# Adjacency chunks loaded as 16 transfers over 128 partitions, and four smaller changes of order and engine

## The chip, the cores and the metric

The kernel runs on one core of a Trainium2 chip. The metric is device time in microseconds (us): 2998.48 us is the median of three runs of the kernel before. A profile is of one execution of its own.

## The reference

Two graph layers over N = 8192 nodes of 128 features, with one dense 8192 x 8192 adjacency matrix `adj` in float32 (256 MB), each followed by a residual and a layer norm. Cut to what is computed:

```python
messages = x @ W_msg + b_msg
logits = (messages @ W_q) @ (messages @ W_k).T / sqrt(128) + gate_bias
aggregated = (sigmoid(logits) * adj * adj) @ messages
u = relu(concat([x, aggregated], 1) @ W_upd + b_upd)
x1 = layernorm(x + layernorm(u) * ln_gamma + ln_beta)
dinv = rsqrt(sum(adj + I, axis=-1))
h = ((adj + I) * dinv[:, None] * dinv[None, :]) @ x1
out = layernorm(x1 + relu(h @ W + b))
```

The first layer needs every tile of `adj` beside its logits; the second needs all of `adj` again with `y = dinv * x1`, which is known for a group of rows only when the first layer has finished with them.

## The kernel before

**Tiles.** Nodes are cut in 8 column groups of 1,024 (`CW`, `NC`) and 16 row blocks of 512 (`RB`). A *chunk* is one block by one group, 512 x 1,024, 2 MB. It lies in SBUF as `nat[128, 16, 256]`: the 1,024 columns are cut in four (`A`) blocks of 256, one for each 32 partitions, and the 512 rows in 16 (`C`) of 32. VectorE turns it with 32 x 32 transposes into four tiles `adjT` of 128 x 1,024 (ring of 8, line 898).

**Steps.** The program is a list of steps worked through by all engines in the same order, tied with semaphores. There are 8 ranges of 64 gate steps (512), and then a tail. A gate step takes one tile: TensorE computes its logits (line 750, six matmuls of 128 x 512, two PSUM buffers `lg`), ScalarE squares the tile into `sq` (557) and takes the sigmoid (561), VectorE multiplies both (905), GpSimd adds the tile to the degrees (428 to 433), TensorE adds `sq` times the messages to `acc` (765). In the step loop TensorE does `logits(step + 1)`, then the hops of the step, then `aggregate(step)`.

**Hops.** The second layer's product, tile by tile. Four tiles of one block and group are a *visit*, accumulated in one bank of `hop_ps` and added to `sT` (917). Half of the tiles go as one float32 matmul pair (790), half split in a high and a low part (`adj_hi` by ScalarE 568, `adj_lo` by GpSimd 437; matmuls 797). Where `y` of the group is already known when the gate step needs the chunk, the hop uses the same tile (224 tiles, "fused"); the others need the chunk loaded once more (72 chunks, `nat_h`, against 128 in `nat_g`). `Plan.add_range` says in which steps they are done: from slot `HOP_SLOT` = 6 of a range on, and 8 visits are kept for the tail.

**Loads.** Both streams of chunks have two buffers. When the last tile of a chunk is turned, the chunk after next of the stream is loaded: `load_chunk` issues one transfer of 512 KB for each block of 32 partitions, blocks 0 and 1 from SyncE (SP) and 2 and 3 from ScalarE (ACT) (`next_chunk`). The first two hop chunks of a range are loaded whole by ACT at step 17 (`first_chunks`). Both queues feed the same 16 DMA engines. Line 266 is the transfer in both.

**Between ranges** a chain of small work ends a group of 1,024 rows (`MID` gives each link its step in the next range): degrees, update, relu, transpose to rows, statistics on VectorE (`moments`), square root on ScalarE (`deviation1`, 2), reciprocal and `nmr` on VectorE (`inverse`), norm on ScalarE (`norm1`, 2), gamma, beta and residual on GpSimd, then `y`. `FIN` does the same for the eight groups of the output at the end.

Of the kernel before, what the change touches and what calls it, by code (L numbers as in the profile page):

```python
# [6 lines left out]
F32R = mybir.dt.float32r  # L7
ALU = mybir.AluOpType
# [3 lines left out]
BLK = 32  # L12
A = P // BLK
# [41 lines left out]
class Visit:  # L55
    block: int
    col: int
    first_hop: int
    last_hop: int = -1
    fused: bool = False  # L60


class Plan:
    def __init__(self):
        self.tiles, self.gates, self.hops, self.splits, self.visits = [], [], [], [], []
        self.hops_of, self.tiles_of = [], []
        self.chunks = ([], [])
        self.chunk_range = []
        self.kept = []
        for rg in range(NC):  # L70
            self.add_range(rg)
        self.tail = len(self.hops_of)
        self.add_tail()

# [11 lines left out]
    def hop(self, t, step, fused):  # L86
        if t.v == 0:
            self.visits.append(Visit(t.block, t.col, len(self.hops), fused=fused))
        t.hop, t.visit = len(self.hops), len(self.visits) - 1
# [5 lines left out]
        self.visits[-1].last_hop = t.hop  # L95

    def add_range(self, rg):
        todo = [(b, rg - 1) for b in range(2 * rg)]
        back = todo[2 * rg - (KEPT_BACK - len(self.kept)):] if rg == NC - 1 else []
        todo = todo[:len(todo) - len(back)]  # L100
        for q in range(SLOTS):
            col, own = (rg + q // 2) % NC, 2 * rg + q % 2
            fused = col < rg
            now = 0
            if q >= HOP_SLOT and todo:
                ahead = sum((rg + p // 2) % NC < rg for p in range(q, SLOTS))
                now = max(0, min(len(todo), 2 - fused, -(-(len(todo) + ahead) // (SLOTS - q)) - fused))
            units = [(b, v) for b, c in todo[:now] for v in range(V)] + [(own, v) for v in range(V) if fused]
            todo = todo[now:]
            mine = []  # L110
            for v in range(V):
                step = len(self.hops_of)
                self.hops_of.append([])
                self.tiles_of.append([])
                t = self.tile(own, col, v, False, step)
                t.gate = len(self.gates)
                self.gates.append(t)
                mine.append(t)
                for b, w in units[len(units) * v // V:len(units) * (v + 1) // V]:
                    if fused and b == own:  # L120
                        self.hop(mine[w], step, True)
                    else:
                        self.hop(self.tile(b, rg - 1, w, True, step), step, False)
        self.kept += todo + back

    def add_tail(self):
# [3 lines left out]
        for n in range(0, len(units), 2):  # L130
# [3 lines left out]
            for b, col, v in units[n:n + 2]:  # L134
                self.hop(self.tile(b, col, v, True, step), step, False)
# [5 lines left out]
def build(nc, x, adj, W_msg, b_msg, W_q, W_k, gate_bias, W_upd, b_upd, ln_gamma, ln_beta, W1, b1, out):  # L141
# [14 lines left out]
    with ctx:  # L156
# [29 lines left out]
        degs, root, sd, rstd, nmr = (sb(n, [P, KT]) for n in ("degs", "root", "sd", "rstd", "nmr"))  # L186
        stats = sb("stats", [P, KT, 6])
# [12 lines left out]
        def mid_tiles(c):  # L200
# [23 lines left out]
        acc0_out, acc1_out, deg_ps, deg_rd, upd_ps, relu_rd, rows_ps, var1, sd1, inv1, n_rd, beta_rd, gam_rd, n2_rd = sems(  # L224
            "acc0_out", "acc1_out", "deg_ps", "deg_rd", "upd_ps", "relu_rd", "rows_ps", "var1", "sd1", "inv1", "n_rd",
            "beta_rd", "gam_rd", "n2_rd")
        var2, sd2, inv2, x1_rd, y_rd, yhi_rd, ylo_rd, yt_ps, yt_added, chain = sems(
            "var2", "sd2", "inv2", "x1_rd", "y_rd", "yhi_rd", "ylo_rd", "yt_ps", "yt_added", "chain")
        z_ps, z_rd, zb_rd, zr_rd, var3, sd3, inv3, o_rd = sems(
            "z_ps", "z_rd", "zb_rd", "zr_rd", "var3", "sd3", "inv3", "o_rd")  # L230
# [50 lines left out]
        def visits_before(step):  # L281
            return sum(len(h) and sum(t.v == 0 for t in h) for h in plan.hops_of[:step])
# [9 lines left out]
        late = [n for n, w in enumerate(visits) if w.first_hop >= hops_before(plan.tail) and w.col < NC - 2]  # L292

        def y_of(t):
# [3 lines left out]
            if t.gate < 0 and t.visit in late:  # L298
                return (len(fused_loads) - 1) % 2
# [10 lines left out]
        def _(sp):  # L310
# [94 lines left out]
        def _(pool):  # L405
# [38 lines left out]

            def affine(c):
                rows, res = mid_tiles(c)[3], mid_tiles(c)[2]
                pool.wait_ge(n_rd, c + 1)
# [629 lines left out]
```

## Time and profile before

| | us |
|---|---|
| median of 3 runs | 2998.48 (2998.05 to 3000.09) |
| the profiled execution, device time | 2996.48 |
| its span, first to last instruction | 2994.4 |
| TensorE busy | 2635.8 (88%) |
| GpSimd busy | 1991.5 (67%) |
| VectorE busy | 1728.8 (58%) |
| ScalarE busy | 1516.8 (51%) |

PE is TensorE's matmuls and PEld its weight loads, DVE is VectorE, ACT ScalarE, POOL GpSimd, SP SyncE; a name with q behind it (SPq, ACTq) is the queue's own instruction, here a DMA issue. L266 is line 266. A busy share is an average over the span: what holds the kernel up is read from the waits. A wait for several semaphores is put down to the one that came last.

### The profile page before, as it was taken

Reading aid. Unit: us, or ns where it says so; the run is one execution under the profiler, and the core shown is the slowest. Engines: PE = TensorE matmul, PEld = TensorE weight load, DVE = VectorE, ACT = ScalarE, POOL = GpSimd, SP = SyncE. Lnnn points to the kernel's source line nnn. Section 1 sums busy time; section 2 is a strip of 40 time slices with the busy share of each in tenths; the row PEclk is TensorE's granted clock in tenths of the full one; section 3 lists DMA queues with packets and bytes.
Section 4 is the critical chain, followed back from the end, with each engine's and each line's share of the span. In section 5 each row is a group of like instructions: output and inputs, shape, how many; then the busy total and the mean of one; then the engine's idle time right before and its main releaser. Section 6 shows DMA issues by size and latency. Waiting matters only on the chain.

```text
span 2994.4 us, 25977 instructions
## 1 busy us (share of the span) xinstructions
PE 2635.8 (88%) x8326; PEld 1587.0 (53%) x8326; DVE 1728.8 (58%) x1929; ACT 1516.8 (51%) x1729; POOL 1991.5 (67%) x1321
## 2 busy tenths in 40 slices
PE   7888969987998799969998799987999879997765
PEld 4555535554565466536664466644666546664443
DVE  5555647665656575547555466654665546656454
ACT  4555645564456455545456454464454644443233
POOL 4666548675776578748877577665777767775443
PEclk9999989998999899979999899998999989999887
DMA  9888978979887897879777787786877677849994
GB/s 223 211 211 224 211 193 190 203 188 204 196 190 184 227 235 157 192 181 271 179 183 181 201 226 209 173 196 169 225 207 188 168 189 211 228 112 217 200 198 105
DMA packets 494686, 588.28 MB, mean 196 GB/s; under 512 B 18387, under 2 KB 453334, under 8 KB 494550
## 3 DMA queue, kind: packets, MB, share of 16 engines
q10 hardware_dynamic: 254144, 327.45, 43.5%
q1 hardware_dynamic: 240406, 259.17, 36.7%
q8 instruction: 66, 1.08, 0.2%
q14 instruction: 70, 0.57, 0.1%
HBM read 548.54 MB, written 38.01 MB: 196 GB/s over the span
## 4 chain that ended last, share of the span: by engine, by line
PE 64%; DMA 11%; issue 6%; POOL 6%; ACT 5%; DVE 4%; ACTq 3%; SPq 1%; DVEq 0%; POOLq 0%
PE acc L765 23%; PE lg L750 18%; PE hop_ps L790 12%; PE hop_ps L797 10%; DMA nat_g<-in_adj 5%; DMA nat_h<-in_adj 4%; ACTq L266 3%; DMA nat_h<-in_x 2%; POOL degp L433 2%; POOL degp L431 2%; POOL adj_lo L437 1%; DVE sq L905 1%; DVE adjT L898 1%; ACT lg L561 1%; ACT nat_h L589 1%
## 5 line engine op out<-in xcount | busy, mean ns | idle before, releaser
L765 PE MATMUL acc<-sq,m_sb 128*128 128x512 f32 x2048 | 1022.5, 624 | 192.1 <-DVE sq L905 192.0
L905 DVE TENSOR_TENSOR sq<-lg,sq 128x1024 f32<-128x1024 f32 x512 | 621.5, 1214 | 752.7 <-ACT lg L561 752.4
L750 PE MATMUL lg<-q_sb,k_sb 128*128 128x512 f32 x3072 | 1027.3, 471 | 2.4 <-issue 2.4
L561 ACT ACTIVATE lg<-lg,gb_col 128x1024 f32<-128x1024 f32 x512 | 556.4, 1087 | 916.4 <-PE lg L750 809.7
L437 POOL TENSOR_TENSOR adj_lo<-adjT,adj_hi 128x1024 fp32r<-128x1024 f32 x256 | 609.3, 2381 | 581.0 <-ACT adj_hi L568 580.7
L898 DVE STREAM_TRANSPOSE adjT<-nat_g 128x1024 f32<-128x1024 f32 x512 | 623.7, 1226 | 318.3 <-DMA nat_g<-in_adj 182.2
L750 PEld LDWEIGHTS lg<-q_sb,k_sb 128*128 128x128 f32 x3072 | 597.7, 195 | 357.9 <-issue 244.1
L431 POOL TENSOR_TENSOR degp<-degp,adjT 128x512 f32<-128x512 f32 x496 | 635.0, 1280 | 105.6 <-DVE adjT L898 70.8
L765 PEld LDWEIGHTS acc<-sq,m_sb 128*128 128x128 f32 x2048 | 397.2, 198 | 548.3 <-issue 315.0
L433 POOL TENSOR_TENSOR degp<-degp,adjT 128x512 f32<-128x512 f32 x496 | 634.4, 1279 | 38.9
L557 ACT ACTIVATE sq<-adjT 128x1024 f32<-128x1024 f32 x512 | 537.9, 1051 | 69.9 <-DVE adjT L898 64.3
L790 PE MATMUL hop_ps<-adjT,y_f 128*128 128x512 f32 x1024 | 496.8, 609 | 17.5 <-issue 12.4
L797 PE MATMUL hop_ps<-adj_hi,y_s 128*128 128x512 f32 x1024 | 438.7, 469 | 28.6 <-POOL adj_lo L437 28.6
L568 ACT ACTIVATE adj_hi<-adjT 128x1024 fp32r<-128x1024 f32 x256 | 269.3, 1055 | 322.9 <-DVE adjT L898 190.0
L898 DVE STREAM_TRANSPOSE adjT<-nat_h 128x1024 f32<-128x1024 f32 x288 | 345.8, 1220 | 108.5 <-DMA nat_h<-in_adj 108.5
L790 PEld LDWEIGHTS hop_ps<-adjT,y_f 128*128 128x128 f32 x1024 | 198.7, 196 | 168.6 <-issue 148.6
L797 PEld LDWEIGHTS hop_ps<-adj_hi,y_s 128*128 128x128 f32 x1024 | 194.9, 190 | 121.0 <-POOL adj_lo L437 44.0
L797 PE MATMUL hop_ps<-adj_lo,y_s 128*128 128x512 f32 x512 | 201.6, 394 | 0.0
L797 PEld LDWEIGHTS hop_ps<-adj_lo,y_s 128*128 128x128 f32 x512 | 98.0, 191 | 56.6 <-issue 42.3
L917 DVE TENSOR_TENSOR sT<-hop_ps,sT 128x512 f32<-128x512 f32 x114 | 77.7, 681 | 39.9 <-PE hop_ps L797 39.8
L417 POOL TENSOR_TENSOR nat_h<-nat_h 128x1024 fp32r<-128x1024 f32 x7 | 16.6, 2374 | 81.3 <-ACT nat_h L544 81.3
L839 PE MATMUL lg<-w,sT 128*128 128x128 f32 x128 | 27.7, 404 | 47.3 <-DVE sT L917 35.2
(95 smaller groups left out, 685.9 us busy)
## 6 DMA issues: line engine op xcount, KB each, us to landing
nat_g<-in_adj SPq DMA_DIRECT2D x260, 512.0 KB, 8.9
nat_g<-in_adj ACTq DMA_DIRECT2D x252, 512.0 KB, 7.1
nat_h<-in_adj ACTq DMA_DIRECT2D x172, 512.0 KB, 9.2
nat_h<-in_adj SPq DMA_DIRECT2D x116, 512.0 KB, 7.8
k_sb<-k_split ACTq DMA_DIRECT2D x56, 1024.0 KB, 8.7
m_sb<-messages ACTq DMA_DIRECT2D x56, 512.0 KB, 6.2
y_s<-y_split SPq DMA_DIRECT2D x21, 512.0 KB, 10.5
k_split<-k_sb SPq DMA_DIRECT2D x8, 1024.0 KB, 5.4
```

The lines of the kernel that those rows point to most:

```text
L431: nc.gpsimd.tensor_tensor(to, to, first, ALU.add).then_inc(deg_done, 1)
L433: nc.gpsimd.tensor_tensor(to, to, second, ALU.add).then_inc(deg_done, 1)
L437: nc.gpsimd.tensor_tensor(adj_lo[t.split % SPLIT][:, :], adjT[t.n % RING][:, :], adj_hi[t.split % SPLIT][:, :].bitcast(F32), ALU.subtract) ...
L557: nc.scalar.activation(sq[g % SQR][:, :], adjT[t.n % RING][:, :], ACT.Square).then_inc(squared, 1)
L561: nc.scalar.activation(lg[g % 2][:, :], lg[g % 2][:, :], ACT.Sigmoid, bias=gb_col[:, :], scale=float(D) ** -0.5).then_inc(probs, 1)
L568: nc.scalar.activation(adj_hi[t.split % SPLIT][:, :], adjT[t.n % RING][:, :], ACT.Copy).then_inc(hi_done, 1)
L750: last = nc.tensor.matmul(lg[g % 2][:, bank(slot)], k_sb[j % 2][:, kp, tile_at(2 * t.v + slot)], q_sb[:, qp, bank(h)], start=(kp == 0 and ...
L765: last = nc.tensor.matmul(acc[:, bank(h)], m_sb[j % 2][:, tile_at(2 * t.v + slot)], sq[g % SQR][:, bank(slot)], start=(at in (0, V) and sl ...
L790: last = nc.tensor.matmul(to, y_f[n][:, tile_at(t.v + slot)], adjT[t.n % RING][:, bank(slot)], start=(t.v == 0 and slot == 0), stop=False)
L797: last = nc.tensor.matmul(to, y_s[n][:, yp, tile_at(t.v - 1 + slot)], half[:, bank(slot)], start=False, stop=(t.v == V - 1 and slot == 1 a ...
L898: nc.vector.transpose(adjT[t.n % RING][:, :].rearrange("p (k c s) -> p k c s", k=2, s=BLK), nat[t.chunk % 2][:, :, 2 * t.v * BLK:(2 * t.v ...
L905: nc.vector.tensor_tensor(sq[g % SQR][:, :], lg[g % 2][:, :], sq[g % SQR][:, :], ALU.mult).then_inc(gated, 1)
```

## The change

- `load_chunk` cuts a chunk the other way: 16 transfers of 128 KB, each for 32 rows of `adj` (`nat[:, c, :]`, all 128 partitions, 1 KB each), the source walked as 4 x 32 x 256. All are issued by SP; ACT issues no chunk any more. The first two hop chunks of a range are loaded at steps 24 and 28 of it.
- TensorE does `aggregate(step - 1)` in place of `aggregate(step)`; `sq` has four buffers.
- The square roots and reciprocals of the norms and of the degrees are made on GpSimd, from an integer first guess and three Newton steps on 128 x 8, each operation waiting for the one before (`link`).
- The norms of the chain between ranges, and the scaling to `y`, are done in two halves of four instructions in steps of their own.
- Hop-only tiles are spread evenly over the steps 32 to 63 of a range, tile by tile, and 12 visits are kept for the tail (56 steps of hops in place of 48).

```diff
-SQR = 3
+SQR = 4
 LEAD = 5
-HOP_SLOT = 6
-KEPT_BACK = 8
+HOP_START = 32
+KEPT_BACK = 12
 SPLIT_V = (1, 3)
 
-MID = dict(evac0=-3, deg=0, evac1=1, deg_rd=1, cols=0, upd=3, relu=4, beta=4, rows=5, stat1=6, root1=7, inv1=8,
-           norm1=8, affine=9, stat2=11, root2=12, inv2=13, norm2=13, y=14, yhi=15, ylo=16, x1=14, keep=17, yt=20, yadd=21)
-FIN = dict(res=-4, z=1, scale=2, bias=3, stat=4, root=5, inv=6, norm=6, out=7)
+MID = dict(evac0=-3, deg=0, evac1=1, deg_rd=1, cols=0, dinv=2, upd=3, relu=4, beta=4, rows=5, stat1=6, inv1=6,
+           norm1a=8, norm1b=9, gamma=9, affine=10, stat2=12, inv2=12, norm2a=14, norm2b=15, ya=16, yb=17, x1=16,
+           yhi=18, ylo=18, keep=19, yt=20, yadd=21, first0=24, first1=28)
+HALVES = (range(KT // 2), range(KT // 2, KT))
+FIN = dict(res=-4, z=1, scale=2, bias=3, stat=4, inv=4, norm=5, out=6)
...
-        back = todo[2 * rg - (KEPT_BACK - len(self.kept)):] if rg == NC - 1 else []
+        back = todo[2 * rg - KEPT_BACK:] if rg == NC - 1 else []
         todo = todo[:len(todo) - len(back)]
-        for q in range(SLOTS):
+        self.kept += back
+        units = [(b, c, v) for b, c in todo for v in range(V)]
+        placed = 0
+        for at in range(RANGE):
+            step = len(self.hops_of)
+            self.hops_of.append([])
+            self.tiles_of.append([])
+            q, v = divmod(at, V)
             col, own = (rg + q // 2) % NC, 2 * rg + q % 2
-            fused = col < rg
-            now = 0
-            if q >= HOP_SLOT and todo:
-                ahead = sum((rg + p // 2) % NC < rg for p in range(q, SLOTS))
-                now = max(0, min(len(todo), 2 - fused, -(-(len(todo) + ahead) // (SLOTS - q)) - fused))
-            units = [(b, v) for b, c in todo[:now] for v in range(V)] + [(own, v) for v in range(V) if fused]
-            todo = todo[now:]
-            mine = []
-            for v in range(V):
-                step = len(self.hops_of)
-                self.hops_of.append([])
-                self.tiles_of.append([])
-                t = self.tile(own, col, v, False, step)
-                t.gate = len(self.gates)
-                self.gates.append(t)
-                mine.append(t)
-                for b, w in units[len(units) * v // V:len(units) * (v + 1) // V]:
-                    if fused and b == own:
-                        self.hop(mine[w], step, True)
-                    else:
-                        self.hop(self.tile(b, rg - 1, w, True, step), step, False)
-        self.kept += todo + back
+            t = self.tile(own, col, v, False, step)
+            t.gate = len(self.gates)
+            self.gates.append(t)
+            if col < rg:
+                self.hop(t, step, 0)
+            upto = len(units) * max(0, at + 1 - HOP_START) // (RANGE - HOP_START)
+            for b, c, w in units[placed:upto]:
+                self.hop(self.tile(b, c, w, True, step), step, 1 if rg + q // 2 >= NC else b % 2)
+            placed = upto
...
-        def load_chunk(eng, hop_only, n, parts=range(A)):
+        def load_chunk(eng, hop_only, n):
             block_, col = plan.chunks[hop_only][n]
             nat, came = (nat_h if hop_only else nat_g)[n % 2], (h_in if hop_only else g_in)[n % 2]
-            for a in parts:
-                src = adj[block_ * RB:(block_ + 1) * RB, col * CW + a * (CW // A):col * CW + (a + 1) * (CW // A)]
-                eng.dma_start(nat[a * BLK:(a + 1) * BLK, :, :],
-                              src.rearrange("(c s) w -> s c w", s=BLK)).then_inc(came, DMA)
+            for c in range(C):
+                src = adj[block_ * RB + c * BLK:block_ * RB + (c + 1) * BLK, col_at(col)]
+                eng.dma_start(nat[:, c, :], src.rearrange("s (a w) -> a s w", a=A)).then_inc(came, DMA)
...
-                            load_chunk(sp, t.hop_only, t.chunk + 2, (0, 1))
+                            load_chunk(sp, t.hop_only, t.chunk + 2)
...
+                for n in range(2):
+                    if (c := at_mid(f"first{n}", step)) is not None and c < NC - 1:
+                        sp.wait_ge(x1_kept, DMA * (c + 1))
+                        sp.wait_ge(y_rd, 2 * (c + 1))
+                        load_chunk(sp, True, [i for i, r in enumerate(plan.chunk_range) if r == c + 1][n])
...
+            def link(op):
+                links[0] += 1
+                op.then_inc(chain, 1)
+                pool.wait_ge(chain, links[0])
+
+            def rsqrt(dst, src, plus):
+                link(nc.gpsimd.tensor_scalar(root[:, :], src, plus, None, ALU.add))
+                link(nc.gpsimd.tensor_scalar(dst.bitcast(I32), root[:, :].bitcast(I32), -0.5, float(0x5F3759DF),
+                                             ALU.mult, ALU.add))
+                for n in range(3):
+                    link(nc.gpsimd.tensor_tensor(sd[:, :], dst, dst, ALU.mult))
+                    link(nc.gpsimd.tensor_tensor(sd[:, :], sd[:, :], root[:, :], ALU.mult))
+                    link(nc.gpsimd.tensor_scalar(sd[:, :], sd[:, :], -0.5, 1.5, ALU.mult, ALU.add))
+                    link(nc.gpsimd.tensor_tensor(dst, dst, sd[:, :], ALU.mult))
+
+            def inverse():
+                rsqrt(rstd[:, :], mv[:, :, 1], EPS)
+                link(nc.gpsimd.tensor_scalar(sd[:, :], mv[:, :, 0], -1.0, None, ALU.mult))
+                return nc.gpsimd.tensor_tensor(nmr[:, :], sd[:, :], rstd[:, :], ALU.mult)
+
+            def invert_degrees(c):
+                pool.wait_ge(deg_rd, c + 1)
+                rsqrt(dinv[:, c * KT:(c + 1) * KT], degs[:, :], 1.0)
+
+            def invert1(c):
+                pool.wait_ge(var1, c + 1)
+                pool.wait_ge(x1_rd, 2 * c)
+                inverse().then_inc(inv1, 1)
...
-            def first_chunks(c):
-                act.wait_ge(x1_kept, DMA * (c + 1))
-                act.wait_ge(yhi_rd, c + 1)
-                for i in [i for i, r in enumerate(plan.chunk_range) if r == c + 1][:2]:
-                    load_chunk(act, True, i)
-
-            def next_chunk(t):
-                n = t.chunk + 2
-                if t.v == V - 1 and n < len(plan.chunks[t.hop_only]):
-                    if not t.hop_only or plan.chunk_range[n] == plan.chunk_range[t.chunk]:
-                        act.wait_ge(turned, t.n + 1)
-                        load_chunk(act, t.hop_only, n, (2, 3))
...
-            def deviation1(c):
-                act.wait_ge(var1, c + 1)
-                act.wait_ge(deg_rd, c + 1)
-                nc.scalar.activation(root[:, :], degs[:, :], ACT.Sqrt)
-                nc.scalar.activation(sd[:, :], mv[:, :, 1], ACT.Sqrt, bias=eps_col[:, :]).then_inc(sd1, 1)
...
-            def normalise(dst, src):
-                for k in range(KT):
+            def normalise(dst, src, tiles_=range(KT)):
+                for k in tiles_:
...
-                normalise(mid_tiles(c)[3], mid_ps(c)).then_inc(n_rd, 1)
-
-            def deviation2(c):
-                act.wait_ge(var2, c + 1)
-                nc.scalar.activation(sd[:, :], mv[:, :, 1], ACT.Sqrt, bias=eps_col[:, :]).then_inc(sd2, 1)
-
-            def norm2(c):
+                normalise(mid_tiles(c)[3], mid_ps(c), HALVES[part]).then_inc(n_rd, 1)
+
+            def norm2(c, part):
                 act.wait_ge(inv2, c + 1)
-                normalise(mid_tiles(c)[4], mid_tiles(c)[3]).then_inc(x1_rd, 1)
-
-            def scale_y(c):
-                act.wait_ge(x1_rd, c + 1)
+                normalise(mid_tiles(c)[4], mid_tiles(c)[3], HALVES[part]).then_inc(x1_rd, 1)
...
-                    pe.wait_ge(added, max(0, t.visit - 1))
+                    pe.wait_ge(added, visit.before + 1)
...
-                if step < GATES:
-                    aggregate(step)
+                if 0 < step <= GATES:
+                    aggregate(step - 1)
...
-                    dve.wait_ge(came[t.chunk % 2], A * DMA * (t.chunk // 2 + 1))
+                    dve.wait_ge(came[t.chunk % 2], C * DMA * (t.chunk // 2 + 1))
...
-            def inverse():
-                links[0] += 1
-                nc.vector.reciprocal(rstd[:, :], sd[:, :]).then_inc(chain, 1)
-                dve.wait_ge(chain, links[0])
-                return nc.vector.scalar_tensor_tensor(out=nmr[:, :], in0=mv[:, :, 0], scalar=-1.0, in1=rstd[:, :],
-                                                      op0=ALU.mult, op1=ALU.mult)
...
-    nc = _bacc.Bacc("TRN2", target_bir_lowering=False, num_devices=1, dynamic_dma_scratch_size=4096)
+    nc = _bacc.Bacc("TRN2", target_bir_lowering=False, num_devices=1, dynamic_dma_scratch_size=1024)
```

On SP, in the middle of the program, a pair of chunks (one of each stream) and their neighbours; before, with 32x16x256 as what one transfer writes:

```order
L266 DMA nat_g<-in_adj 32x16x256 x2
L266 DMA nat_h<-in_adj 32x16x256 x2
L333 DMA y_f<-y_whole 128x512
L334 DMA y_s<-y_split 128x1024
L266 DMA nat_g<-in_adj 32x16x256 x2
L266 DMA nat_h<-in_adj 32x16x256 x2
```

and after:

```order
L272 DMA nat_g<-in_adj 128x1x256 x16
L272 DMA nat_h<-in_adj 128x1x256 x16
L334 DMA y_f<-y_whole 128x512
L335 DMA y_s<-y_split 128x1024
L272 DMA nat_g<-in_adj 128x1x256 x16
L272 DMA nat_h<-in_adj 128x1x256 x16
```

SP has 16 issues for a chunk where it had 2; the other 2 stood on ACT. On ACT, in a stretch of a range with hop-only tiles, around a load of `k_sb`, before:

```order
L500 DMA k_sb<-k_split 128x2x1024
L557 ACTIVATE sq<-adjT 128x1024
L568 ACTIVATE adj_hi<-adjT 128x1024
L561 ACTIVATE lg<-lg,gb_col 128x1024
L557 ACTIVATE sq<-adjT 128x1024
L568 ACTIVATE adj_hi<-adjT 128x1024
L266 DMA nat_h<-in_adj 32x16x256 x2
L561 ACTIVATE lg<-lg,gb_col 128x1024
L557 ACTIVATE sq<-adjT 128x1024
L505 DMA m_sb<-messages 128x1024
```

and after:

```order
L562 DMA k_sb<-k_split 128x2x1024
L606 ACTIVATE sq<-adjT 128x1024
L610 ACTIVATE lg<-lg,gb_col 128x1024
L606 ACTIVATE sq<-adjT 128x1024
L617 ACTIVATE adj_hi<-adjT 128x1024 x2
L610 ACTIVATE lg<-lg,gb_col 128x1024
L606 ACTIVATE sq<-adjT 128x1024
L610 ACTIVATE lg<-lg,gb_col 128x1024
L606 ACTIVATE sq<-adjT 128x1024
L567 DMA m_sb<-messages 128x1024
```

Squares, sigmoids and loads of `k_sb` and `m_sb` follow each other as they did; the chunk issue between them is gone, and `m_sb` is asked for a step later. What `aggregate(step - 1)` moves can't be seen in such rows, since the sequence logits, hops, aggregate reads the same; the product that is multiplied is the one of the step before.

## Rows read from the trace of the kernel before

**Rows 1.** The page: busy times, DMA share of forty slices (tenths), DMA packets.

```profile
PE 2635.8 (88%) x8326; PEld 1587.0 (53%) x8326; DVE 1728.8 (58%) x1929; ACT 1516.8 (51%) x1729; POOL 1991.5 (67%) x1321
...
DMA  9888978979887897879777787786877677849994
...
DMA packets 494686, 588.28 MB, mean 196 GB/s; under 512 B 18387, under 2 KB 453334, under 8 KB 494550
```

**Rows 2.** Waits, all engines: waiting group <- releaser: us, times, longest.

```profile
PE acc L765 <- DVE sq L905: 192.0, 53, 12.9
...
DVE adjT L898 <- DMA nat_g<-in_adj: 182.2, 49, 11.6
...
DVE adjT L898 <- DMA nat_h<-in_adj: 108.5, 23, 10.1
```

**Rows 3.** Timeline, 999 to 1011 us: start, duration, work, [idle before].

```profile
1006.35 1.25 DVE L898 STREAM_TRANSPOSE adjT<-nat_g 128x1024 f32<-128x1024 f32 x1 [10.98 <-DMA nat_g<-in_adj]
1007.52 1.19 DVE L905 TENSOR_TENSOR sq<-lg,sq 128x1024 f32<-128x1024 f32 x1
...
1008.76 0.50 PEld L765 LDWEIGHTS acc<-sq,m_sb 128*128 128x128 f32 x2 [6.83 <-DVE sq L905]
```

**Rows 4.** DMA, 1017 to 1020 us: packets, and queue: packets, MB, share.

```profile
DMA packets 668, 0.67 MB, mean 223 GB/s; under 512 B 16, under 2 KB 668, under 8 KB 668
...
q10 hardware_dynamic: 668, 0.67, 110.6%
```

**Rows 5.** DMA, 2039 to 2042 us.

```profile
DMA packets 1053, 1.05 MB, mean 349 GB/s; under 512 B 32, under 2 KB 1053, under 8 KB 1053
...
q10 hardware_dynamic: 527, 0.52, 55.9%
q1 hardware_dynamic: 526, 0.52, 54.6%
```

**Rows 6.** DMA, 31 to 34 us.

```profile
DMA packets 274, 1.04 MB, mean 347 GB/s; under 512 B 17, under 2 KB 21, under 8 KB 274
...
q1 hardware_dynamic: 274, 1.04, 102.5%
```

**Rows 7.** DMA issues of the whole run: queue, count, KB each, us to landing.

```profile
nat_g<-in_adj SPq DMA_DIRECT2D x260, 512.0 KB, 8.9
...
gb_col<-in_L_gnn_gate_bias SPq DMA_DIRECT2D x1, 0.5 KB
agg_col<-in_L_gnn_ln_gamma SPq DMA_DIRECT2D x1, 0.5 KB
```

**Rows 8.** Timeline of SP's queue, 5 to 30 us.

```profile
6.61 1.92 SPq L266 DMA_DIRECT2D nat_g<-in_adj  x4
8.58 0.85 SPq L313 DMA_DIRECT2D nat_h<-in_x  x1
9.47 9.72 SPq L266 DMA_DIRECT2D nat_g<-in_adj  x4
```

**Rows 9.** Windows: length; busy by engine (count); granted clock; DMA share; GB/s.

```profile
2700.00:2720.00 20.00, 20.00 (x68) 11.96 (x67) 10.46 (x11) 6.94 (x8) 13.86 (x6) 1.00 1.10 210
2960.00:2994.00 34.00, 12.66 (x45) 8.29 (x44) 9.53 (x41) 14.25 (x40) 7.59 (x4) 0.75 0.19 47
```

**Rows 10.** Groups of instructions: busy, mean ns of one | idle before.

```profile
L561 ACT ACT_TABLE_LOAD x15 | 19.2, 1283 | 0.3
...
L953 DVE SCALAR_TENSOR_TENSOR nmr<-mv,rstd 128x8 f32<-128x8 f32 x24 | 12.9, 537 | 0.8
...
L409 POOL MEMSET eps_col<- 128x1 f32 x1 | 0.1, 88 | 0.0
```

**Rows 11.** Cores: span and mean granted TensorE clock.

```profile
core 0: 2994.4 us, clock 0.936
```

More of the change, by code:

```diff
@@ L7 @@
 F32R = mybir.dt.float32r
+I32 = mybir.dt.int32
 ALU = mybir.AluOpType
@@ L57 @@
     col: int
+    bank: int
     first_hop: int
@@ L60 @@
     fused: bool = False
+    before: int = -1
 class Plan:
@@ L73, in __init__ @@
         self.add_tail()
+        self.visits.sort(key=lambda w: w.last_hop)
+        for n, w in enumerate(self.visits):
+            w.before = max((m for m, u in enumerate(self.visits[:n]) if u.bank == w.bank), default=-1)
+        for t in self.hops:
+            t.visit = next(n for n, w in enumerate(self.visits)
+                           if (w.block, w.col) == (t.block, t.col))
     def tile(self, block, col, v, hop_only, step):
@@ L84, in tile, with hop @@
         return t
-    def hop(self, t, step, fused):
+    def hop(self, t, step, bank):
+        t.hop = len(self.hops)
         if t.v == 0:
-            self.visits.append(Visit(t.block, t.col, len(self.hops), fused=fused))
-        t.hop, t.visit = len(self.hops), len(self.visits) - 1
+            self.visits.append(Visit(t.block, t.col, bank, t.hop, fused=not t.hop_only))
         if t.v in SPLIT_V:
@@ L134, in add_tail @@
             for b, col, v in units[n:n + 2]:
-                self.hop(self.tile(b, col, v, True, step), step, False)
+                self.hop(self.tile(b, col, v, True, step), step, b % 2)
         for _ in range(12):
@@ L281, in visits_before @@
         def visits_before(step):
-            return sum(len(h) and sum(t.v == 0 for t in h) for h in plan.hops_of[:step])
+            return sum(sum(t.v == V - 1 for t in h) for h in plan.hops_of[:step])
         def hops_before(step):
@@ L290, in build @@
         fused_loads = [(rg, c) for rg in range(NC) for c in range(rg - 1)]
-        late = [n for n, w in enumerate(visits) if w.first_hop >= hops_before(plan.tail) and w.col < NC - 2]
         def y_of(t):
@@ L480, in _ @@
                     add_beta(c)
+                if (c := at_mid("dinv", step)) is not None:
+                    invert_degrees(c)
+                if (c := at_mid("inv1", step)) is not None:
+                    invert1(c)
+                if (c := at_mid("gamma", step)) is not None:
+                    gamma(c)
                 if (c := at_mid("affine", step)) is not None:
                     affine(c)
+                if (c := at_mid("inv2", step)) is not None:
+                    invert2(c)
                 if (c := at_mid("ylo", step)) is not None:
@@ L486, in _ @@
                     add_bias(c)
+                if (c := at_fin("inv", step)) is not None:
+                    invert3(c)
         @block.scalar
@@ L627, in scale_z @@
                 last.then_inc(z_rd, 1)
-            def deviation3(c):
-                act.wait_ge(var3, c + 1)
-                nc.scalar.activation(sd[:, :], mv[:, :, 1], ACT.Sqrt, bias=eps_col[:, :]).then_inc(sd3, 1)
             def norm3(c):
@@ L661, in _ @@
                     square(step + 1)
-                    next_chunk(gates[step + 1])
-                if step % (2 * V) == 1 and NC <= (j := step // (2 * V) + 1) < NC * NC:
+                if step % (2 * V) == 2 and NC <= (j := step // (2 * V) + 1) < NC * NC:
                     load_m(j)
@@ L701, in _ @@
                     scale_z(c)
-                if (c := at_fin("root", step)) is not None:
-                    deviation3(c)
                 if (c := at_fin("norm", step)) is not None:
@@ L936, in degrees @@
                 dve.wait_ge(deg_ps, c + 1)
-                nc.vector.tensor_scalar(degs[:, :], mid_ps(c)[:, 0:KT], 1.0, None, ALU.add).then_inc(deg_rd, 1)
+                nc.vector.tensor_copy(degs[:, :], mid_ps(c)[:, 0:KT]).then_inc(deg_rd, 1)
             def moments(src):
@@ L1050, in _ @@
                     stat3(c)
-                if (c := at_fin("inv", step)) is not None:
-                    invert3(c)
 _INS = ['x', 'adj', 'L0_gnn_W_msg', 'L0_gnn_b_msg', 'L0_gnn_W_q', 'L0_gnn_W_k', 'L0_gnn_gate_bias',
```

99 lines of the change are left out of this document (46 added, 53 removed).

## The prediction

> **What bounds the kernel now.** I read the busy table and its forty slices first [rows 1]. TensorE (PE) is busy 2635.8 of 2994.4 us, 88%, and the sixteen DMA engines are at 0.7 to 0.9 in nearly every slice, 196 GB/s on average: two resources are near their ends, and no other engine is over 67%. So I ask which of the two the waits end on. In the table of waits [rows 2] PE waits 192.0 us for the gate product `sq` of VectorE (DVE), and DVE in turn waits 182.2 + 108.5 = 290.7 us for chunks of the adjacency matrix (`nat_g`, `nat_h`). The timeline of one such place [rows 3] shows the order: DVE is idle 10.98 us for a chunk, then turns the tile, multiplies the gate, and only then PE goes on, 6.83 us late. DMA is what stalls this kernel; PE is the next bound behind it.
>
> Two views then say what the DMA rate depends on. In 3 us in which only ACT's queue, q10, carries chunk packets (32 partitions each, the upper two of the four blocks) sixteen engines move 223 GB/s [rows 4]. In 3 us in which both queues (q1 is SP's) carry them, lower and upper blocks together, they move 349 GB/s [rows 5], as much as packets of 4 KB to all partitions do (347) [rows 6]. So for 1 KB packets the count of partitions written at a time is what matters, not the packet. Per engine and packet: 652 packets of 1 KB (668 less 16 small) in 16 x 3 us give 48,000/652 = **73.6 ns**; 1,021 (1053 less 32) give **47.0 ns**.
>
> **The chunk transfers.** A chunk is 512 rows x 1,024 columns, 2 MB, 2,048 packets of 1 KB; 200 chunks make 409,600 packets, 419.4 MB of the 588.28 [rows 1]. Before, a chunk is 4 transfers, destination 32 partitions x 16 rows, source walked as 32 x 16 x 256. After, it is 16 transfers of 128 KB, destination 128 partitions, but source walked as 4 x 32 x 256: the first (slowest) dimension of the source counts 4. [...] The 35 groups of issues add up to 1,128 transfers; three of them have one row (`agg_col`, 0.5 KB each), three fill a 128x1 vector (`gb_col` and two like it) [rows 7]. [...] The page has 18,387 under 512 B [rows 1]. [...]
>
> [...]
>
> The sum, made as the time of the busiest engine among those four:
> - chunk packets: 409,600/4 = 102,400 per engine. At 47.0 ns 4,813 us; at 73.6 ns 7,537 us. [...] I take one packet in eight at the slow value: 50.3 ns, **5,153 us**.
> - the rest of the traffic: 588.28 - 419.4 = 168.9 MB, spread over 16 as before, 10.55 MB per engine at 347/16 = 21.7 GB/s [rows 6]: **487 us**. It shares the same four engines, so it adds.
> - no chunk on its way: some 8 us at the start [rows 8], and the end, where the last 34 us have a DMA share of 0.19 [rows 9]: **50 us** with the last hops.
> - places where SP, which now issues every chunk in one line, stands before a wait while the four engines run dry: nothing in the trace gives it; between 0 and the 24 us that one chunk takes (512 packets per engine at 47.0 ns), in each of the 7 later ranges; I take **60 us**.
>
> Together 5,750 us of span; what lies around the span is 2.1 us (2996.48 against 2994.4), and the median of the runs, 2998.48, is 2.0 above the profiled one, both far below the error here. Forecast **5,750 us**. The floor, no clashes and no dry places, is 4,813 + 487 + 50 = 5,350; I set the low end at 5,150 for a 4% error of the packet time. Everything in step gives 7,537 + 487 + 50 = 8,074, with the dry places 8,134.
>
> **Is another engine slower than that?** [...] SP: 3,200 chunk transfers at 0.48 us (1.92 us for four [rows 8]) are 1,536 us in all, 7.7 us for one chunk against the 24 us that it then takes to land: hidden. Behind a full queue the same four took 9.72 us [rows 8]; SP will stand there most of the time, and y and residual loads queue behind it on SP; they are asked for steps ahead.
>
> **The other parts,** all beside the DMA, so 0 in the forecast; each has its price if that cover is gone.
> - Aggregation a step later (and a fourth `sq`): no instruction more; PE no longer stands before `sq` of the same step. Worth at most the 192.0 us [rows 2], but what DVE waits for there is the chunk, so most of it only moves to the next logits, which wait for the same product.
> - Inverse roots on GpSimd: per range 14 + 16 + 16 small instructions, 16 more per output column, 8 x 62 = 496, each with a wait for the one before. No such row exists: between 88 ns (the memset of one column) and 537 ns (DVE's `nmr`) [rows 10], 44 to 266 us on an engine with 1,003 us idle; I take 0.2 us each, 99 us. On the last output column it stands on the path: 16 x 0.2 = 3.2 us against about 1.0 before. ACT loses its table loads to Sqrt and back, of 1.283 us each [rows 10].
> - Norms in halves: same instructions. Queue changes: the first hop chunks move from ACT at step 17 to SP at steps 24 and 28, behind x1 of step 16; 8 steps of 5 us cover it.
> - Hop units spread evenly, 12 rather than 8 visits left for the tail: the same 512 hop tiles, 16 of them moved behind the gates, where PE has no logits beside them. Neutral while chunks set the pace.
>
> **Rivals.**
> [...]
> - B, **not slower**: the cut is finer than the first dimension and all 16 engines carry each transfer. Then a transfer writes all partitions at once, chunks move at 349 rather than 223 GB/s whatever the queues do [rows 4, 5], and the chunk waits go: of PE's 192.0 us some 150, and with a steadier clock (mean 0.936 now [rows 11], so 2 x 0.064 x 2994 = 383 us at the lower level) perhaps 60 more: 2,998 - 150 - 60 = 2,790 us, between 2,650 and 2,950. It decides from 8 engines up: 409,600/8 x 47.0 ns + 487 is 2,893 us. For it: nothing in the trace shows a cut into 4. [...]
> - C: 16 engines, but 16 issues from one queue, the last piece of each chunk 7.7 us behind its first, give the gain back: 2,990 to 3,100 us.
>
> **Chances.** Four engines mostly out of step (5,150 to 6,600): 0.60. A, 6,600 to 8,150: 0.25. B: 0.10. C and all else: 0.05, of which 0.01 within 0.2%. The range from the first two holds 0.85; B is left out of it. Faster by over 0.2% 0.10, within 0.2% (about what a measurement of this kernel can tell) 0.01, slower 0.89.
>
> **What would show it.** Right: mean DMA share falls to about a third, GB/s to about 100, packets of 4 bytes fall per chunk transfer from 16 to 4 (3,200 x 4 instead of 800 x 16: the same 12,800), SP's sixteen issues of a chunk take over 20 us, DVE's wait for `nat_g` and `nat_h` in the thousands of us, PE busy share under 60% with a lower clock. Wrong: a DMA share near 0.8 with packets under 512 B up by 38,400 would be sixteen engines, B or C. [...]

## The result, and the profile after

The changed kernel takes **4968.0 us**, the median of four runs (4964.68 to 4969.4), against 2998.27 us: a ratio of 1.657, 95% interval 1.654 to 1.660. The forecast of 5,750 had the sign and the cause, and was 782 us too long; the low end of its range, 5,150, lies above the result. It failed on one term of its sum, the time of the chunk packets: 5,153 us were put down and 4,362 us measured.

The page of the changed kernel, the lines that answer to [rows 1]:

```profile
PE 2924.5 (59%) x8326; PEld 1715.2 (35%) x8326; DVE 1702.6 (34%) x1873; ACT 1468.5 (30%) x1668; POOL 2085.0 (42%) x1817
...
DMA  3344333333333333333333333333333433222232
...
DMA packets 494707, 588.45 MB, mean 118 GB/s; under 512 B 18387, under 2 KB 453334, under 8 KB 494550
...
q1 hardware_dynamic: 464278, 481.49, 28.3%
q10 hardware_dynamic: 30272, 105.13, 6.8%
```

The DMA share has fallen from 0.7 to 0.9 down to 0.3, though DMA is what everything waits for. The slices are a mean over sixteen engines; four of them at work all the time and twelve with the rest of the traffic read as 0.3. The packets tell how many worked: 18,387 under 512 B, the same number as before, while the chunk transfers have become 3,200 instead of 800 and the other 328 transfers are the same. So a chunk transfer has a quarter of the small packets that it had, 12,800/3,200 = 4 for 12,800/800 = 16. The time of the engines has fallen with them: a stretch with chunk packets alone took 110.6% of sixteen engines' time before [rows 4], and takes 27.2% now (1491 to 1494 us, below). So each ran on 4 engines.

Waits of all engines (columns as in [rows 2]):

```profile
DVE adjT L926 <- DMA nat_g<-in_adj: 1695.7, 119, 34.6
...
PE lg L778 <- DVE sq L933: 1085.5, 95, 31.0
...
DVE adjT L926 <- DMA nat_h<-in_adj: 1021.4, 54, 34.4
```

VectorE waits 1695.7 + 1021.4 = 2,717 us for chunks where it waited 290.7 [rows 2]. TensorE's 1085.5 us before the logits are the same wait one engine on: the product it needs is late because the tile was. Cores view, as [rows 11]:

```profile
core 0: 4967.5 us, clock 0.776
```

Timeline of the changed kernel, two chunks one after the other (columns as in [rows 3]):

```profile
2005.23 1.25 DVE L926 STREAM_TRANSPOSE adjT<-nat_g 128x1024 f32<-128x1024 f32 x1 [13.54 <-DMA nat_g<-in_adj]
...
2007.64 2.93 PE L778 MATMUL lg<-q_sb,k_sb 128*128 128x512 f32 x6 [11.39 <-DVE sq L933]
...
2029.88 1.25 DVE L926 STREAM_TRANSPOSE adjT<-nat_g 128x1024 f32<-128x1024 f32 x1 [13.29 <-DMA nat_g<-in_adj]
...
2032.29 2.93 PE L778 MATMUL lg<-q_sb,k_sb 128*128 128x512 f32 x6 [10.23 <-DVE sq L933]
```

In this stretch, which has no hop-only tiles, a chunk is used every 25 us (2005.23 to 2029.88), 13.29 us of which VectorE stands idle. The queue of SP in another stretch, and a window of 3 us with chunk packets alone, 1491 to 1494 us (as [rows 4]):

```profile
1413.90 107.10 SPq L272 DMA_DIRECT2D nat_g<-in_adj  x70
```

```profile
DMA packets 291, 0.29 MB, mean 96 GB/s; under 512 B 9, under 2 KB 291, under 8 KB 291
...
q1 hardware_dynamic: 291, 0.29, 27.2%
```

282 packets of 1 KB (291 less 9) in 4 x 3 us of engine time are **42.6 ns** each; this time from one packet to the next on an engine is called its pitch below. SP issues 70 transfers in 107.10 us, 1.53 us each. The first four of the program, with nothing queued before them, took 0.60 each (SP's queue, 6.5 to 8.9 us):

```profile
6.60 2.38 SPq L272 DMA_DIRECT2D nat_g<-in_adj  x4
```

An issue brings each of the four engines 32 packets, 1.36 us of work at 42.6 ns, and there is the other traffic: SP, at 0.60 us with nothing queued, has come down to the pace of the engines.

### The profile page after: what moved, and what is told of

Read it like the earlier page. It is cut to its first block and busy times, and to the rows that moved or that the text cites. A ratio compares the mean times of both kernels' runs of the same rounds, so it can differ in the third digit from the quotient of the medians.

```text
span 4967.5 us, 28779 instructions
## 1 busy us (share of the span) xinstructions
PE 2924.5 (59%) x8326; PEld 1715.2 (35%) x8326; DVE 1702.6 (34%) x1873; ACT 1468.5 (30%) x1668; POOL 2085.0 (42%) x1817
## 2 busy tenths in 40 slices
DMA packets 494707, 588.45 MB, mean 118 GB/s; under 512 B 18387, under 2 KB 453334, under 8 KB 494550
## 5 line engine op out<-in xcount | busy, mean ns | idle before, releaser
L778 PE MATMUL lg<-q_sb,k_sb 128*128 128x512 f32 x3072 | 1079.3, 492 | 1095.6 <-DVE sq L933 1085.5
L926 DVE STREAM_TRANSPOSE adjT<-nat_g 128x1024 f32<-128x1024 f32 x512 | 627.2, 1228 | 1719.6 <-DMA nat_g<-in_adj 1695.7
L778 PEld LDWEIGHTS lg<-q_sb,k_sb 128*128 128x128 f32 x3072 | 638.6, 212 | 1493.9 <-DVE sq L933 1056.2
L818 PE MATMUL hop_ps<-adjT,y_f 128*128 128x512 f32 x1024 | 597.5, 720 | 483.1 <-DVE sT L945 384.0
L926 DVE STREAM_TRANSPOSE adjT<-nat_h 128x1024 f32<-128x1024 f32 x288 | 346.7, 1221 | 1033.5 <-DMA nat_h<-in_adj 1021.4
L793 PEld LDWEIGHTS acc<-sq,m_sb 128*128 128x128 f32 x2048 | 419.5, 206 | 395.7 <-issue 360.2
L818 PEld LDWEIGHTS hop_ps<-adjT,y_f 128*128 128x128 f32 x1024 | 228.4, 230 | 715.3 <-DVE sT L945 406.3
L825 PE MATMUL hop_ps<-adj_hi,y_s 128*128 128x512 f32 x1024 | 402.7, 442 | 40.5 <-POOL adj_lo L443 40.5
L825 PEld LDWEIGHTS hop_ps<-adj_hi,y_s 128*128 128x128 f32 x1024 | 209.2, 204 | 140.5 <-POOL adj_lo L443 82.2
L825 PE MATMUL hop_ps<-adj_lo,y_s 128*128 128x512 f32 x512 | 212.9, 416 | 0.0
L434 POOL TENSOR_TENSOR degp<-adjT 128x512 f32<-128x512 f32 x16 | 20.3, 1266 | 229.6 <-PE hop_ps L837 205.0
```

What stands on the lines that cost most here:

```text
L778: last = nc.tensor.matmul(lg[g % 2][:, bank(slot)], k_sb[j % 2][:, kp, tile_at(2 * t.v + slot)], q_sb[:, qp, bank(h)], start=(kp == 0 and ...
L793: last = nc.tensor.matmul(acc[:, bank(h)], m_sb[j % 2][:, tile_at(2 * t.v + slot)], sq[g % SQR][:, bank(slot)], start=(at in (0, V) and sl ...
L818: last = nc.tensor.matmul(to, y_f[n][:, tile_at(t.v + slot)], adjT[t.n % RING][:, bank(slot)], start=(t.v == 0 and slot == 0), stop=False)
L825: last = nc.tensor.matmul(to, y_s[n][:, yp, tile_at(t.v - 1 + slot)], half[:, bank(slot)], start=False, stop=(t.v == V - 1 and slot == 1 a ...
L926: nc.vector.transpose(adjT[t.n % RING][:, :].rearrange("p (k c s) -> p k c s", k=2, s=BLK), nat[t.chunk % 2][:, :, 2 * t.v * BLK:(2 * t.v ...
```

## Experiments

All times are medians; the kernel before, run beside them, took 3,000.8 to 3,003.8 us in the sets of timed runs.

### How many engines: the first source dimension

Three kernels differ from the changed one in one place, `load_chunk`: each transfer reads as many bytes in as many 1 KB pieces, to the same 128 partitions, from the same queue, but from a rectangle with another number of columns. The values of `adj` land in other places than they should and some are read more than once, so the result is not the layers' output; nothing of the work is left out.

```diff
-                src = adj[block_ * RB + c * BLK:block_ * RB + (c + 1) * BLK, col_at(col)]
-                eng.dma_start(nat[:, c, :], src.rearrange("s (a w) -> a s w", a=A)).then_inc(came, DMA)
+                row, left = block_ * RB + c * BLK, col // 4 * 4 * CW
+                src = adj[row:row + 8, left:left + 4096]
+                eng.dma_start(nat[:, c, :], src.rearrange("s (a w) -> a s w", a=16)).then_inc(came, DMA)
```

That is the one with 16; 8 has 16 rows x 2,048 columns and `a=8`, 2 has 64 rows x 512 columns and `a=2`.

With 8:

> The changed kernel, but each chunk transfer reads 16 rows x 2,048 columns instead of 32 x 1,024, walked as 8 x 16 x 256: same count, same bytes, same 1 KB packets to all 128 partitions, first source dimension 8 instead of 4. The adjacency values land in other places than they should; nothing of the work is left out. Theory A (the engines follow the first source dimension): 8 engines, 51,200 chunk packets each at 42.4 ns (4,968 less 487 and 138 us, over 102,400) = 2,171 us, plus 487 and 50, is a DMA floor of 2,710 us, so that TensorE and the other engines bound it again: 2,850 us, 2,750 to 3,000; packets under 512 B rise from 18,387 by 12,800 to 31,187. Theory B (what costs is one queue with 16 small issues for a chunk): nothing changes, 4,900 to 5,030 us.

With 16:

> As the one with 8, but 8 rows x 4,096 columns for each transfer, walked as 16 x 8 x 256: first source dimension 16, same count, bytes and packets; the adjacency values land in other places than they should. Theory A: 16 engines, packets under 512 B 56,787, time at the engines' bound, 2,790 us (2,700 to 2,950), no more than 2% from the run with 8. If sixteen engines share a limit near 350 GB/s, 1 KB packets take about 47 ns of an engine's time rather than 42.4, else they reach 385 GB/s. Theory B: 4,900 to 5,030 us.

With 2:

> As the runs with 8 and 16, with 64 rows x 512 columns in each transfer, walked as 2 x 64 x 256: first source dimension 2 (the adjacency values land in other places than they should). Theory A: two engines, 204,800 chunk packets each at 42.5 ns = 8,704 us, plus 487 of other traffic and 138 of start, end and dry places: 9,330 us (9,100 to 9,600); packets under 512 B 18,387 - 6,400 = 11,987. A rate that belonged to the queue or the source rows and not to the engines would give less than 9,000.

| first source dimension | time, us | packets under 512 B | chunk transfers' share of them | engines each |
|---|---|---|---|---|
| 2 | 9248.4 (a single run) | 11,987 | 6,400 | 2 |
| 4 (the change) | 4968.0 | 18,387 | 12,800 | 4 |
| 8 | 2973.8 | 31,187 | 25,600 | 8 |
| 16 | 2855.5 | 56,787 | 51,200 | 16 |

The last column is the one before it over 3,200 transfers; the engine time in windows with chunk packets alone agrees with it (below). The counts are those expected, to the packet, and all three times lie in the ranges expected; one expectation missed, that 16 would be within 2% of 8 (it is 4% faster). Ratios to the kernel before are 0.991 (0.989 to 0.993) with 8 and 0.952 (0.950 to 0.954) with 16. DMA lines of the pages with 8 and with 16, and windows with chunk packets alone, of the run with 2 (2000 to 2003 us) and of the one with 8 (1609 to 1612):

```profile
DMA packets 507507, 588.50 MB, mean 198 GB/s; under 512 B 31187, under 2 KB 466134, under 8 KB 507350
```

```profile
DMA packets 533107, 588.60 MB, mean 206 GB/s; under 512 B 56787, under 2 KB 491734, under 8 KB 532950
```

```profile
DMA packets 144, 0.15 MB, mean 48 GB/s; under 512 B 2, under 2 KB 144, under 8 KB 144
...
q1 hardware_dynamic: 144, 0.15, 13.6%
```

```profile
DMA packets 598, 0.58 MB, mean 192 GB/s; under 512 B 36, under 2 KB 598, under 8 KB 598
...
q1 hardware_dynamic: 598, 0.58, 54.5%
```

The chunk packets take 13.6% of sixteen engines' time with 2, 27.2% with 4 (1491 to 1494 us of the changed kernel), 54.5% with 8 and 110.9% with 16 (983 to 986 us, further down): 6.8 to 6.9% for each of the 2, 4, 8 and 16 small packets of a transfer. So their number is the number of engines at work.

With 2, 142 packets in 2 x 3 us are 42.3 ns each, and with 8, 562 in 8 x 3 us are 42.7: the pitch that 4 have. What a transfer reads of a row of `adj` in one piece is 2 KB with 2, 4 KB with 4 and 8 KB with 8, so the pitch does not follow that. 204,800 x 42.3 ns + 487 us of other traffic is 9,150 us, and 98 are left over; with 4, 102,400 x 42.6 + 487 is 4,849, and 119 are left over. So one sum holds for both. The rival that small transfers from one queue are the cause falls: these three have the same size, number and queue, and one of them is faster than the kernel before. The run with 8 is at 2,974, over the 2,850 expected: it isn't at its DMA floor (51,200 x 42.6 + 487 + 110 = 2,778), but by its waits chunks still come late, 535 us in all where the kernel before has 290.7.

```profile
DVE adjT L927 <- DMA nat_g<-in_adj: 269.1, 54, 16.7
DVE adjT L927 <- DMA nat_h<-in_adj: 266.0, 41, 10.5
```

### The chunk part alone, and the other four alone

The kernel before with the new `load_chunk`, all from SP, and the first hop chunks of a range from SP:

```diff
-                            load_chunk(sp, t.hop_only, t.chunk + 2, (0, 1))
+                            load_chunk(sp, t.hop_only, t.chunk + 2)
...
-                    dve.wait_ge(came[t.chunk % 2], A * DMA * (t.chunk // 2 + 1))
+                    dve.wait_ge(came[t.chunk % 2], C * DMA * (t.chunk // 2 + 1))
```

> The kernel before with the chunk transfers of the change alone (16 transfers over all partitions, all from SP, first hop chunks of a range from SP at step 17); all else as before. If the chunk transfers are all of the loss: 4,970 us, 4,850 to 5,100. If the other four parts lose a share of their own: below 4,850.

5025.4 us, ratio 1.675 (1.671 to 1.678). The chunk part is all of the loss and more: beside it the other four take 57 us off (52 if one goes by the ratios to the kernel before; the two were timed in different sets).

The changed kernel with `load_chunk` and `next_chunk` of the kernel before (the first two hop chunks of a range stay where the change put them, on SP at steps 24 and 28):

```diff
-                            load_chunk(sp, t.hop_only, t.chunk + 2)
+                            load_chunk(sp, t.hop_only, t.chunk + 2, (0, 1))
...
+                        load_chunk(act, t.hop_only, n, (2, 3))
```

> The changed kernel with the chunk loads as before (four transfers of 32 partitions, two each from SP and ACT), so the other four parts alone. The theory that they are worth a little beside the chunk waits: 2,900 us, 2,840 to 2,990. The rival, that the longer tail (56 steps of hops for 48) and the roots on GpSimd cost more than the later aggregation gives: 3,000 to 3,060.

2921.0 us, ratio 0.973 (0.971 to 0.975): what the four parts, with that move, are worth when chunks come as before. The longer tail did not eat it up.

### Why a packet took 42.6 ns and not 47.0

The changed kernel, half of its transfers from ScalarE:

```diff
-                            load_chunk(sp, t.hop_only, t.chunk + 2)
+                            load_chunk(sp, t.hop_only, t.chunk + 2, range(0, C, 2))
...
+                        load_chunk(act, t.hop_only, n, range(1, C, 2))
```

> The changed kernel with its 16 transfers of a chunk shared between SP (even) and ACT (odd); four engines as in the change. It asks why a packet took 42.4 ns of an engine's time where I had read 47.0 from the stretch with two queues. If two queues on one engine cost the difference: 102,400 x 47.0 + 487 + 138 = 5,440 us and more. If the pitch belongs to the engine and 47.0 came from all sixteen together: 4,970 us, plus what ScalarE loses while it stands behind full rings with sigmoids waiting, 0 to 300 us.

5189.4 us, in the range of the second reading. A window in which both queues feed the four engines (1522 to 1525 us):

```profile
DMA packets 290, 0.29 MB, mean 96 GB/s; under 512 B 8, under 2 KB 290, under 8 KB 290
...
q1 hardware_dynamic: 145, 0.14, 13.6%
q10 hardware_dynamic: 145, 0.14, 13.6%
```

282 packets in 4 x 3 us, 42.6 ns again. Two queues cost an engine nothing. That leaves the count of engines at work, or the shape of the transfers of [rows 5], 32 partitions each. The run with 16 tells them apart: one queue, 128 partitions a transfer, and in a busy window (983 to 986 us) all sixteen engines at work:

```profile
DMA packets 1090, 0.99 MB, mean 331 GB/s; under 512 B 120, under 2 KB 1090, under 8 KB 1090
...
q1 hardware_dynamic: 1090, 0.99, 110.9%
```

970 packets of 1 KB in 16 x 3 us are 49.5 ns each, the 120 small ones between them counted in. So sixteen at work together are slower each than two, four or eight (42.3 to 42.7), with transfers of either shape; sixteen at 42.6 would be 385 GB/s, and 331, 347 and 349 are what is seen. What it is that sixteen share was not tried. By the waits, the 221 us more than the change come from ScalarE, whose own issues now hold it up:

```profile
DVE sq L943 <- ACT lg L617: 2253.2, 266, 36.6
...
ACT adj_hi L624 <- issue: 1001.6, 71, 22.4
...
ACT lg L617 <- issue: 962.0, 76, 20.4
```

### One issuing engine or two

In the run with 16 SP's issues are a pace of their own. Its queue at the start, where nothing is queued before it:

```profile
6.58 10.26 SPq L273 DMA_DIRECT2D nat_g<-in_adj  x16
```

0.64 us for each transfer, 128 KB in 0.64 us: 204 GB/s. Eight packets on each of 16 engines are 0.4 us of work, so this is SP's own pace and not the engines'. The same kernel with its odd transfers from ScalarE (the edit as above):

> The run with first source dimension 16, its 16 transfers shared between SP (even) and ACT (odd). In that run SP spent 0.64 us for each issue, 10.26 us for a chunk, which allows 204 GB/s and no more. If SP's issue pace is what is left over: 2,780 us (2,740 to 2,830) against 2,855. If ScalarE's eight issues (5.1 us for a chunk, between its sigmoids) cost as much as they give: 2,850 to 2,950.

2946.2 us, 91 more, at the upper end of the second reading. VectorE's waits for chunks fell from 77.5 + 149.1 to 99.4 + 93.6 us, but ScalarE waits 286.4 + 158.6 us on its own issues. What SP's pace alone costs is not shown, since this run pays for the relief on ScalarE:

```profile
ACT lg L618 <- issue: 286.4, 77, 6.4
...
ACT adj_hi L625 <- issue: 158.6, 44, 4.9
```

This raises the question what ScalarE's chunk issues cost with the old transfers. The kernel with the four other parts (2921.0 us), but its four transfers of 32 partitions all from SP and in the order of blocks 0, 2, 1, 3; the cut is against that kernel:

```diff
-        def load_chunk(eng, hop_only, n, parts=range(A)):
+        def load_chunk(eng, hop_only, n, parts=(0, 2, 1, 3)):
...
-                            load_chunk(sp, t.hop_only, t.chunk + 2, (0, 1))
+                            load_chunk(sp, t.hop_only, t.chunk + 2)
...
-                    next_chunk(gates[step + 1])
```

> The four other parts with the four 32-partition transfers of a chunk all from SP, in the order of blocks 0, 2, 1, 3, none from ScalarE. If ScalarE's chunk issues are what the old transfers cost beyond their rate: 2,880 us (2,850 to 2,910) against 2,921. If the rate counts, one queue keeps to one half of the partitions at a time, 217 to 223 GB/s, and loses the stretches in which both queues reach 300 and more: 2,940 to 3,000.

**2834.9 us**, ratio 0.945 (0.943 to 0.947), the fastest kernel of the study, and faster than the range of the first reading (2,850 to 2,910). The second reading, that two queues are needed for the rate, was wrong. Timelines of the queues, first with two transfers from each engine, then with all from SP:

```profile
1407.01 0.84 SPq L272 DMA_DIRECT2D nat_g<-in_adj  x2
...
1413.38 0.87 ACTq L272 DMA_DIRECT2D nat_g<-in_adj  x2
...
1416.46 4.08 ACTq L272 DMA_DIRECT2D nat_h<-in_adj  x1
```

```profile
1409.56 1.90 SPq L272 DMA_DIRECT2D nat_g<-in_adj  x4
```

In this stretch a chunk's second half was asked for 6.4 us after its first (1413.38 against 1407.01), when ScalarE had come so far in its own order, and one issue of ScalarE's, for a chunk of the other stream, took 4.08 us; now all four go in 1.90 us. VectorE's waits for chunks fall from 199.9 + 122.4 to 91.1 + 132.4 us:

```profile
DVE adjT L927 <- DMA nat_h<-in_adj: 132.4, 26, 7.8
...
DVE adjT L927 <- DMA nat_g<-in_adj: 91.1, 15, 10.5
```

The order of the blocks, with `parts=range(A)`:

> As the run with all four transfers from SP, in the order of blocks 0, 1, 2, 3 instead of 0, 2, 1, 3. If the alternation of halves lets one queue go faster: 2,870 to 2,920. If the order plays no part, since each transfer keeps all engines on one half either way: 2,835 us within 0.5%.

2852.6 us, 0.6% more and outside the 0.5% that would have been "no part", but below the 2,870 from which the other reading begins: alternation is worth 18 us. Of the 86 us, then, 68 are the move from ScalarE to SP (2921.0 to 2852.6) and 18 the order. And the kernel before with both (its first two hop chunks of a range still come from ScalarE):

> The kernel before with the four transfers of a chunk all from SP (0, 2, 1, 3) and nothing else of the change. In the kernel with the other four parts this gave 86 us (2,921 to 2,835). If it is the timing of ScalarE's issues that costs, it gives as much here: 2,915 us (2,890 to 2,940). If it only pays beside the later aggregation: 2,960 to 3,000.

2972.6 us, ratio 0.991 (0.989 to 0.993): 28 us, not the 86 that it gave beside the four others. It is in the range of the second reading (2,960 to 3,000): it pays mostly in company. That the company needed is the later aggregation, as that reading says, was not tested.

### The later aggregation

The kernel before with this alone (with it go the fourth `sq` buffer, `m_sb` asked for a step later, and the smaller `dynamic_dma_scratch_size` of the change):

```diff
-                if step < GATES:
-                    aggregate(step)
+                if 0 < step <= GATES:
+                    aggregate(step - 1)
```

> The kernel before with the later aggregation alone (aggregate of the step before, four sq buffers). The prediction said that most of the 192 us of waiting only moves to the logits that follow: 2,975 us, 2,950 to 2,998. If it is instead the part that gives what the four other parts give together (about 80 us): 2,915 to 2,935.

2953.9 us, ratio 0.984 (0.981 to 0.987), 47 us, near the low end of what was expected. Where the 192.0 us of [rows 2] stand now:

```profile
PE lg L750 <- DVE sq L905: 152.9, 31, 13.2
...
DVE adjT L898 <- DMA nat_g<-in_adj: 157.7, 47, 9.6
```

TensorE waits 152.9 us before the logits. The wait moved, less 39 us, as the prediction had it. Undone in the kernel with the four parts (the same lines backwards, and `m_sb` a step earlier; the fourth buffer stays):

> The four other parts without the later aggregation (aggregate of the same step again, four sq buffers kept): undoes it in the kernel with the old chunk transfers. If the later aggregation gives there what it gave alone (1.6% of 3,000, 47 us) and the parts add up: 2,968 us against 2,921 (2,950 to 2,985). If its gain is the same waits as the others': 2,925 to 2,940.

2956.1 us against 2921.0: 35 us, in the range of the first reading (2,950 to 2,985) and under its value, outside that of the second. So of some 80 us of the four parts the later aggregation is some 35 to 47; roots, halves and spreading were not taken apart.

## Why the prediction was wrong

**The count of engines** was right, and was the step on which the forecast stood: 4, seen in the packets of the changed kernel, and following the first source dimension from 2 to 16. The trace of before shows no transfer with 4 in front: there the 4 was the author's estimate. The 18,387 small packets of that kernel's page can be read as 16 for each of 1,125 transfers, one for each of the three of one row, and 3 x 128 data packets of 4 bytes for the three vectors, which is the count exactly. That the small packets count the engines is shown by the runs with 2 to 16, by 6.8 to 6.9% of sixteen engines' time for each. The low share, the rate (118 GB/s for "about 100"), the unchanged number of small packets, SP's sixteen issues (24.5 us for "over 20"), PE's 59% (2924.5 us of it busy) and the lower clock (0.776 for 0.936) came as written.

**The term that was mis-sized** is "chunk packets: 5,153 us". It was made of 47.0 ns for a packet and one in eight at 73.6. Measured: 102,400 x 42.6 ns = 4,362 us, 791 less, which is the whole error (782; the other terms came out 9 us too low). Two steps went into it:
- 47.0 ns was taken as an engine's own speed. It was read where sixteen engines moved 349 GB/s together [rows 5]; two, four and eight engines move 48, 96 and 192, and each needs 42.3 to 42.7. That is 451 us. No row of the trace before had few engines busy with 1 KB packets; the right use of [rows 5] was as an upper bound, with something lower held open, and the low end of the range, "a 4% error", was too close for a number from another regime.
- One packet in eight was put at 73.6 ns, for clashes of two engines on one half of the partitions. That such clashes exist, or how often, no run shows: it was the author's estimate. This was the other 340 us, and all of rival A with its 0.25, every packet at 73.6 ns. The 73.6 ns were read where all sixteen engines together moved 223 GB/s, 32 partitions to a transfer [rows 4]. What the runs showed in its place: with transfers over all 128 partitions the pitch is 42.3 ns with two engines, 42.6 with four (the change) and 42.7 with eight. Which partitions an engine writes, and whether two engines ever were in step, the trace doesn't say.

**Start, end and dry places**: 50 + 60 us predicted, 119 left over. **487 us** for the rest of the traffic can't be told apart from that. **SP** is not the bound, as written, but 0.48 us for an issue was too low: 0.60 for the shape of the change, 0.64 for that of the run with 16. With four engines it is hidden; with sixteen it allows 204 GB/s, and what that costs there is open. One count was misread, without effect: the 1,128 transfers are in 36 groups, not 35.

**Rival B** ended where it was put: 16 engines give 2,855 (2,650 to 2,950 predicted, 2,790 as the value), and "it decides from 8 engines up" (2,893) is the run with 8, 2,974, just under the kernel before. B's 383 us at the lower level of the clock take that level as half; the window of the changed kernel from 1491 to 1494 us shows a clock of 0.50. Rival C, that sixteen issues from one queue give the gain back (2,990 to 3,100), did not come with 16 engines either.

**The other parts** cost nothing beside the DMA, as forecast, but gave some 57 us there, where 0 was put down; by which of them was not tried. The roots were priced at 0.2 us an operation; measured (groups of instructions, as [rows 10]):

```profile
L482 POOL TENSOR_TENSOR sd<-sd,root 128x8 f32<-128x8 f32 x96 | 19.5, 203 | 7.5
L483 POOL TENSOR_SCALAR sd<-sd 128x8 f32<-128x8 f32 x96 | 19.0, 198 | 8.4
...
L477 POOL TENSOR_SCALAR root<-mv 128x8 f32<-128x8 f32 x24 | 5.7, 236 | 358.1 <-DVE mv L972 358.1
```

496 of them at 0.2 us are the 99 us that were written down. With the wait for the one before, one follows another every 0.28 us (19.5 + 7.5 us over 96), so the chain of 16 on the last output column is 4.5 us rather than 3.2.

## What to carry to other kernels

Before a transfer is reshaped, look at the first dimension of its source: here, with 128 partitions as destination in all four runs, the number of DMA engines followed it from 2 to 16, and with it the time from 9,248 to 2,855 us for as many bytes in as many 1 KB packets; the packets under 512 B, 2 to 16 for a chunk transfer, counted the engines. A mean DMA share of 0.3 does not say that DMA has room. A rate read with all engines busy was not one engine's own (47.0 and 49.5 ns a packet here, against 42.3 to 42.7 with 2 to 8 engines): take it as a bound. And try issuing all the pieces of one buffer from one queue that is free to do it at once; half of them behind ScalarE's own work cost 68 us here beside the four other parts, though in the kernel before the same move, with the new order, gave only 28.

## What was not expected of the hardware

- One DMA engine takes a 1 KB packet every 42.3 to 42.7 ns, with 2, 4 or 8 engines at work, from one queue or two; with all sixteen at work it is 47.0 (two queues) and 49.5 (one queue, small packets between).
- The 223 GB/s of sixteen engines with 32 partitions to a transfer, 73.6 ns a packet [rows 4], are not met where 2, 4 or 8 engines serve transfers over all 128 partitions: 48, 96 and 192 GB/s, 42.3 to 42.7 ns.
- An issue of 128 partitions with the source walked as 16 x 8 x 256 takes SP 0.64 us, against 0.48 for 32 x 16 x 256 on both sides [rows 8], although the latter makes four times the packets.
